# A small language-model tower on one core: weight splits placed elsewhere, variance ahead of scaling, sequences embedded and restored within the steps

## The chip, the core and the metric

One core of a Trainium2 chip runs the whole program. The metric is device microseconds from one launch, median of several runs; less is better. Engines run their own instruction streams in order and wait for each other through semaphores: TensorE (PE) multiplies, VectorE (DVE) and ScalarE (ACT) work elementwise, GpSimd (POOL) too, SyncE (SP) issues most transfers.

## What is computed

Eight sequences of 256 tokens, 256 channels, float32 throughout:

```python
h = take(weight * ((mask_u < 0.9) / 0.9), ids)     # embedding with a dropout mask
h = h + causal_attention(norm(h))                  # 16 heads of 64, rotary; W_Q, W_K, W_V, W_O, biases
x = norm(h)
for layer in range(6):
    x = x + local_attention(shift_tokens(x))       # window 64, l2 norms and rotary with scales; Wqkv, Wo
    t = layernorm(shift_tokens(x))                 # shift: upper half of the channels one token later
    a, gate = split(t @ W1 + b1)                   # hidden 682
    x = x + (a * gelu(gate)) @ W2 + b2
out = h + x
```

The kernel keeps h (after the attention) in `hT` (stored to `kept` in device memory and loaded again at the end as `hb`) and the tower's x in `xT`, both with channels on partitions. Products that need more than TensorE's short float32 are made of three: each weight W is split into Wh (rounded) and Wl = W - Wh, each input x into xsh and xsl, and xsh Wh + xsh Wl + xsl Wh is summed.

## The kernel before

**Before the steps.** GpSimd gathers 128 rows at a time by indirect transfers from both tables for all sequences (line 1690). For each sequence VectorE masks and multiplies (L1540, L1543), sums (L1545) and centres (L1548); ScalarE squares with an accumulated sum (L1122); VectorE takes the inverse root by a Newton chain of 11 small instructions (`newton`, L1156 to L1161) and scales (L1556); TensorE turns the product and the normalised rows (L814, L803), and ScalarE copies them to `hT` (L1124) and `xT` (L1111). Only then do the steps begin.

**The steps.** `bodies` lists them; each step works on up to four sequences at once: the projections of one (`b.q`), the attention of the one ahead of it (`b.a`), the layer norm and FFN's first half of the next (`b.f`), and the FFN's second half of the last (`b.d`). Eight global steps come first (causal attention), then 48 local steps, six layers of eight sequences, then three closing steps without projections. The order of every engine's work within a step is written by hand in `global_step` and `local_step` (GpSimd: `body`). The first two global steps and the first local one of every layer are written out, the middle ones are loops.

A step has twelve projection chunks (`project`), evacuated by ScalarE (`evac_chunk`); eight of them are rotated: VectorE multiplies by cosines and sines (`rotate`, L1284, L1288), GpSimd adds (`add_turned`, L1595), and in local steps scales by the l2 norms (`norms` L1604, `scale_qk` L1616). The attention has four units: turn queries and keys (`turn_qk`), evacuate them (`evac_q`, `evac_k`), `scores`, row maxima on VectorE (`maxima`, L1227), exponentials on ScalarE (`exps`, L927), scaling by the inverse sums on VectorE (`scale_p`, L1266, L1269), turning (`turn_ps`, L550), `values`, `evac_o`, `out_project`. The norm is `ln_mean`, `centre`, `squares`, `ln_var`, `variance` (L1311), `ln_turn` (L620), `root` (VectorE copies, GpSimd takes a power, L1587), `ln_spread`, `normalise`, and in local steps `affine` (L1330) and `normal_rest` (copy xnh L1168, rest xnl L1339), for which the FFN's first product `up` (L645) waits. `gate_biases` copies six columns to bG (L1168). `add_ffn` (L1388) adds the FFN's result and frees the bank A1.

**Weight splits.** Next layer's query, key and value weights come in six parts (`CUTS`). ScalarE rounds a part (`cut_qkv`, L882), GpSimd subtracts (L1624): three parts in the last step of a layer, three in the first step of the next. `cut_wo` (L958, L1632) stands in the second step, `cut_w1` on ScalarE and GpSimd (four subtractions, L1638) at the end of the second step. `layer_tables` (L1189, L1193) multiplies the rotary tables by the q and k scales in a layer's first step.

**The end.** After the last step, `restore` takes the eight sequences in turn: VectorE adds hb and xT (L1576), TensorE turns (L832), ScalarE copies (L1135), SyncE stores.

## Time and profile before

| | |
|---|---|
| runs | 3364.24, 3364.34, 3364.39 us; median 3364.34 |
| profiled execution | 3368.2 us, span 3366.4 |
| busy | PE 3179.6 us (94%), DVE 2749.1 (82%), ACT 2306.5 (69%), POOL 1823.5 (54%) |
| chain that ended last | PE 61%, DVE 16%, ACT 11%, issue 10% |

In rows of windows the columns are the stretch, its length, the busy time (and instructions) of PE, PEld (weight loads), DVE, ACT and POOL, the granted clock, the share of the DMA engines and GB/s.

Busy shares are averages over stages with different limits; the timeline of a stage, with the idle time ahead of an instruction and what ended it, says what the stage waits for. In rows of the timeline the columns are start (us from the span's start), duration, engine, line, operation, out<-in with shapes, count, and in brackets the idle time of the engine before it with its releaser.

### The profile page before, as it was taken

Reading aid. Unit: us, or ns where it says so; the run is one execution under the profiler, and the core shown is the slowest. Engines: PE = TensorE matmul, PEld = TensorE weight load, DVE = VectorE, ACT = ScalarE, POOL = GpSimd, SP = SyncE. Lnnn points to the kernel's source line nnn. Section 1 sums busy time; section 2 is a strip of 40 time slices with the busy share of each in tenths; the row PEclk is TensorE's granted clock in tenths of the full one; section 3 lists DMA queues with packets and bytes.
Section 4 is the critical chain, followed back from the end, with each engine's and each line's share of the span. In section 5 each row is a group of like instructions: output and inputs, shape, how many; then the busy total and the mean of one; then the engine's idle time right before and its main releaser. Section 6 shows DMA issues by size and latency. Waiting matters only on the chain.

```text
span 3366.4 us, 86707 instructions
## 1 busy us (share of the span) xinstructions
PE 3179.6 (94%) x28608; PEld 2753.8 (82%) x28608; DVE 2749.1 (82%) x8032; ACT 2306.5 (69%) x6773; POOL 1823.5 (54%) x1101
## 2 busy tenths in 40 slices
PE   3899998899999999999999999999999999999997
PEld 2777777788888888888888888888888888888886
DVE  6787878888888888888888888888888888888874
ACT  2566667767677767677676767676776768676763
POOL 5311124755567565666555675656665556755550
PEclk9999999999999999999999999999999999999998
DMA  4000011000010000100000110001000001100001
GB/s 116 4 5 6 4 35 48 1 1 0 7 37 31 10 0 0 43 14 27 1 0 13 31 33 8 0 0 43 14 27 1 0 7 37 35 6 0 0 0 51
DMA packets 45098, 58.79 MB, mean 17 GB/s; under 512 B 15632, under 2 KB 32012, under 8 KB 44696
## 3 DMA queue, kind: packets, MB, share of 16 engines
q1 hardware_dynamic: 43288, 51.11, 4.9%
q0 software_dynamic: 1536, 4.20, 0.5%
q8 instruction: 151, 2.47, 0.3%
q14 instruction: 123, 1.01, 0.1%
HBM read 51.10 MB, written 4.19 MB: 16 GB/s over the span
## 4 chain that ended last, share of the span: by engine, by line
PE 61%; DVE 16%; ACT 11%; issue 10%; ACTq 0%; DMA 0%; DVEq 0%; POOL 0%; POOLq 0%; SPq 0%
PE A L657 7%; PE A L478 7%; PE A L480 6%; PE A L479 6%; PE T L498 4%; PE O L570 3%; PE S L525 3%; PE T L550 3%; DVE t L1288 3%; ACT Pr L927 3%; PE S L593 3%; PE S L595 3%; PE S L596 3%; DVE Pr L1266 2%; DVE qr L1284 2%
## 5 line engine op out<-in xcount | busy, mean ns | idle before, releaser
L1595 POOL TENSOR_TENSOR qr<-qr,t 128x512 f32<-128x512 f32 x448 | 604.0, 1349 | 960.5 <-DVE t L1288 960.5
L927 ACT ACTIVATE Pr<-Pr,nm 128x128 f32<-128x128 f32 x1536 | 594.5, 388 | 253.1 <-DVE nm L1227 252.6
L478 PE MATMUL A<-Wh,xsh 128*128 128x512 f32 x1344 | 581.0, 432 | 11.0 <-DVE xT L1388 9.9
L479 PE MATMUL A<-Wl,xsh 128*128 128x512 f32 x1344 | 534.7, 398 | 0.0
L480 PE MATMUL A<-Wh,xsl 128*128 128x512 f32 x1344 | 534.4, 398 | 0.0
L1604 POOL TENSOR_TENSOR rn<-ssq,minus_half 128x32 f32<-128x32 f32 x96 | 520.7, 5424 | 0.0
L1616 POOL TENSOR_TENSOR qr<-qr,rn 128x512 f32<-128x512 f32 x384 | 446.5, 1192 | 7.5
L1266 DVE TENSOR_TENSOR Pr<-Pr,rr 128x512 f32<-128x512 f32 x448 | 434.8, 1010 | 7.7
L1227 DVE CUSTOM_DVE_ANT_0 Pr<-S,mk 128x128 f32<-128x128 f32 x1792 | 402.3, 283 | 22.2 <-issue 21.9
L1288 DVE TENSOR_TENSOR t<-raw,tab 128x512 f32<-128x512 f32 x448 | 404.8, 903 | 0.0
L1284 DVE TENSOR_TENSOR qr<-raw,tab 128x512 f32<-128x512 f32 x448 | 367.4, 820 | 9.4 <-ACT raw L860 9.3
L937 ACT ACTIVATE PT<-T 128x512 f32<-128x512 f32 x448 | 245.9, 597 | 172.4 <-PE T L550 171.1
L859 ACT ACTIVATE sq<-A 128x512 f32<-128x512 f32 x384 | 225.8, 588 | 155.8 <-PE A L480 148.5
L478 PEld LDWEIGHTS A<-Wh,xsh 128*128 128x128 f32 x1344 | 255.1, 190 | 75.8 <-issue 17.6
L1587 POOL TENSOR_TENSOR ry<-rt,minus_half 128x2 f32<-128x2 f32 x56 | 39.0, 697 | 503.7 <-DVE rt L1168 503.7
L480 PEld LDWEIGHTS A<-Wh,xsl 128*128 128x128 f32 x1344 | 255.3, 190 | 61.0
L570 PE MATMUL O<-PT,V 128*64 128x128 f32 x1792 | 284.3, 296 | 16.5 <-ACT PT L937 16.5
L860 ACT ACTIVATE raw<-A 128x512 f32<-128x512 f32 x448 | 262.8, 588 | 44.5 <-PE A L480 38.1
L479 PEld LDWEIGHTS A<-Wl,xsh 128*128 128x128 f32 x1344 | 255.8, 190 | 41.7
L927 ACT ACTIVATION_READ_ACCUMULATOR Pr<-Pr,nm 128x1 f32 x1536 | 287.4, 187 | 0.0
L550 PE MATMUL T<-idf,Pr 128*128 128x128 f32 x1792 | 239.8, 275 | 28.7 <-DVE Pr L1266 14.5
L657 PE MATMUL A<-G,W 128*128 128x256 f32 x1152 | 266.0, 381 | 0.7 <-DVE G L1349 0.7
(160 smaller groups left out, 8593.2 us busy)
## 6 DMA issues: line engine op xcount, KB each, us to landing
Wraw<-in_l_wqkv SPq DMA_DIRECT2D x72, 256.0 KB, 3.0
W1raw<-in_l_w SPq DMA_DIRECT2D x6, 1408.0 KB, 6.0
Wo<-in_l_wo SPq DMA_DIRECT2D x6, 1024.0 KB, 5.6
W<-in_l_w SPq DMA_DIRECT2D x6, 640.0 KB
kept<-hT SPq DMA_DIRECT2D x8, 256.0 KB, 2.5
qr<-kept SPq DMA_DIRECT2D x1, 2048.0 KB, 7.8
tab<-in_tab_l SPq DMA_DIRECT2D x6, 256.0 KB, 3.3
Wraw<-in_wq SPq DMA_DIRECT2D x4, 256.0 KB, 5.8
```

Source lines behind the costliest of these rows:

```text
L478: mm(ps[:, :], xsh[:, k, toks], Wh[:, k, kind, cols], start=(k == 0 and b.q.kind == "L"), stop=False)
L479: mm(ps[:, :], xsh[:, k, toks], Wl[:, k, kind, cols], start=False, stop=False)
L480: last = mm(ps[:, :], xsl[:, k, toks], Wh[:, k, kind, cols], start=False, stop=(k == KD - 1))
L657: last = mm(A[1][:, o * SEQ:(o + 1) * SEQ], W2[:, m, o * P:(o + 1) * P], G[:, m, :], start=(m == 0), stop=(m == MT - 1))
L927: last = f(x, x, ACT.Exp, bias=nm[:, u % 2, i:i + 1], scale=-1.0, accum_out=rs[:, u % 2, i:i + 1])
L1227: return v.tensor_tensor_reduce(to, of, mask, -1.0, 3e38, ALU.add, ALU.min, least_to)
L1266: v.tensor_tensor(x, x, r[:, :, a, :, None].to_broadcast((P, 2, TT, P)), ALU.mult).then_inc(v_p, 1)
L1284: v.tensor_tensor(qr[:, t, kind, half * HALF:(half + 1) * HALF].rearrange("p (h d) -> p h d", d=DH), r.rearrange("p (h d) -> p h d", d=DH) ...
L1288: v.tensor_tensor(t2[:, slot % 2, :].rearrange("p (h x d) -> p h x d", x=2, d=32), r.rearrange("p (h x d) -> p h x d", x=2, d=32)[:, :, :: ...
L1595: p.tensor_tensor(chunk(slot), chunk(slot), t2[:, slot % 2, :], ALU.add).then_inc(g_add, 1)
L1604: p.tensor_tensor(rn[:, half, :], ssq[:, half, :], minus_half[:, 0:1].to_broadcast((P, 4 * 8)), ALU.pow).then_inc(g_rn, 1)
L1616: p.tensor_tensor(x, x, rn[:, half, i * 8:(i + 1) * 8, None].to_broadcast((P, 8, DH)), ALU.mult).then_inc(g_rot, 1)
```

## The change

- **Embedding in the steps.** Buffers for one sequence (`gwb`, `gub`). Sequence 0 is embedded ahead of the steps; sequence s + 1 in global step s: centred on VectorE, squared on ScalarE, its inverse root by a power on GpSimd (`embed_root`), scaled on VectorE, turned on TensorE, copied by ScalarE. GpSimd gathers sequence s + 2 towards the end of global step s. The Newton chain goes. All global steps are written out, without a loop.
- **First weights.** Four of the six first splits stand ahead of the steps, on GpSimd one ahead of the first input's split and three behind it, two in the first step (GpSimd: behind a gather).
- **Restoring in the closing step** that has an FFN's first half: seven sequences there, in four buffers; one at the end.
- **Global steps.** `variance` ahead of `scale_p(b, 0)`; `project(b, 3)` ahead of `turn_ps(b, 0)`.
- **Layer changes.** Splits of parts at other places on ScalarE and GpSimd; `cut_wo` on GpSimd behind two adds instead of three; W1 split by columns (768 that `up` reads first, then 640) instead of by rows, on ScalarE in the second step behind its last probabilities and on GpSimd in the third step, the first half behind a wait for the scaling of unit 0; `layer_tables` ahead of the row maxima of unit 0.

The diff, cut to its core:

```diff
+W1CUTS = (slice(FULL, W1N), slice(0, FULL))
...
-            with eng.Fori(3, SEQS - 1) as s:
+            for s in range(3, SEQS):
                 g(s, s - 1, s - 2)
-            g(SEQS - 1, SEQS - 2, SEQS - 3)
...
 # TensorE, up
+                if slot in (0, 3):
+                    pe.wait_ge(g_w1l, 2 * b.f.layer + 1 + slot // 3)
 # TensorE, global_step
+                project(b, 3)
                 turn_ps(b, 0)
-                project(b, 3)
...
                 values(b, 2)
+                if embeds(b):
+                    embed(b.q.seq + 1)
+                    turn_norm(b.q.seq + 1)
 # ScalarE, before the steps
-            pairs(act, embed)
...
+            cut_qkv(0, 0)
+            cut_qkv(0, 1)
+            embed_squares(0)
+            keep_embedded(0)
+            cut_qkv(0, 2)
+            cut_qkv(0, 3)
+            keep_norm(0)
 # ScalarE, cut_w1
-                for k in range(KD):
-                    f(W1h[:, k, :], W1raw[:, k, :], ACT.Copy).then_inc(a_w1h, 1)
+                f(W1h[:, :, W1CUTS[i]], W1raw[:, :, W1CUTS[i]], ACT.Copy).then_inc(a_w1h, 1)
 # VectorE
+            def embed_centred(s):
+                dve.wait_ge(gathered, 64 * (s + 1))
...
+            def embed_variance(s):
+                dve.wait_ge(a_esq, s + 1)
...
+            def embed_normalised(s):
+                dve.wait_ge(g_eroot, s + 1)
...
 # VectorE, global_step
                 evac_k(b, 0)
+                if embeds(b) and b.f:
+                    embed_centred(b.q.seq + 1)
+                if b.q.kind == "L":
+                    layer_tables(b)
                 maxima(b, 0)
...
                 rotate(b, 0)
-                scale_p(b, 0)
                 if b.f:
                     variance(b)
+                scale_p(b, 0)
+                if embeds(b) and b.f is None:
+                    embed_centred(b.q.seq + 1)
...
                 rotate(b, 2)
+                if embeds(b):
+                    embed_variance(b.q.seq + 1)
                 scale_p(b, 1)
...
                 maxima(b, 2)
+                if embeds(b):
+                    embed_normalised(b.q.seq + 1)
                 evac_q(b, 3)
 # VectorE, local_step
                     take_rest(b)
+                if first and b.q.kind == "L":
+                    layer_tables(b)
                 if b.a:
                     maxima(b, 0)
                     evac_k(b, 1)
+                if closing(b):
+                    for s in range(4):
+                        restore(s)
...
                     variance(b)
-                if first and b.q.kind == "L":
-                    layer_tables(b)
 # GpSimd, body
+                if third:
+                    pool.wait_ge(v_p, part(b, 0, 2))
+                    cut_w1(b, 0)
                 if b.f:
                     root(b)
                 if b.q:
-                    for slot in range(3):
-                        add_turned(b, slot)
+                    add_turned(b, 0)
+                    add_turned(b, 1)
+                if third:
+                    cut_w1(b, 1)
                 if b.a and isinstance(b.a.seq, int) and b.a.seq == 0:
                     cut_wo(b)
-                if b.q:
-                    add_turned(b, 3)
                 if start and b.a:
                     cut_qkv(*later[0])
                     cut_qkv(*later[1])
                 if b.q:
+                    add_turned(b, 2)
+                if later and (b.a or not start):
+                    cut_qkv(*later[2 if start else 0])
+                if b.q:
+                    add_turned(b, 3)
...
                     scale_qk(b, (0, 1, 2, 3))
                 if later and not start:
-                    cut_qkv(*later[0])
+                    cut_qkv(*later[1])
+                if b.a and embeds(b):
+                    embed_root(b.q.seq + 1)
...
                     add_turned(b, 7)
+                if embeds(b) and b.q.seq + 2 < SEQS:
+                    gather(b.q.seq + 2)
 # GpSimd, before the steps
+            gather(0)
+            cut_qkv(0, 0)
             pool.wait_ge(zeroed, 5)
+            embed_root(0)
+            pool.wait_ge(v_xs, 1)
+            for i in range(1, 4):
+                cut_qkv(0, i)
             bodies(pool, body)
```

On ScalarE, in a layer's last step the three roundings now follow `evac_chunk(4)`, the warm-up of the exponential's table, and `evac_p(2)` (before: that warm-up, `evac_p(2)`, `evac_o(3)`); in its first step the second and third follow `evac_p(0)` and `evac_o(0)` (before: `evac_o(0)` and `exps(2)`).

## Rows read from the trace of the kernel before

**Rows 1.** Windows: a global step, a local step, four steps around a layer change

```profile
332.62:390.58 57.96, 53.73 (x482) 44.96 (x481) 45.10 (x170) 36.81 (x130) 10.90 (x9) 1.00 0.01 5
797.00:853.30 56.30, 55.97 (x516) 49.24 (x515) 47.29 (x136) 39.95 (x118) 31.46 (x20) 1.00 0.00 0
...
1369.10:1605.00 235.90, 226.43 (x2057) 196.76 (x2056) 196.14 (x546) 170.06 (x479) 154.67 (x89) 1.00 0.10 30
```

**Rows 2.** Timeline of the start: first gather to first projection

```profile
6.66 0.95 POOL L1690 DMA_INDIRECT gu<-in_emb_u,idx  x1 [0.30 <-issue]
...
11.31 0.43 DVE L1540 TENSOR_SCALAR gu<-gu 128x512 f32<-128x512 f32 x1 [1.33 <-DMA gu<-in_emb_u,idx]
...
25.23 0.58 ACT L1111 ACTIVATE xT<-T 128x512 f32<-128x512 f32 x1
...
73.05 0.76 PE L476 MATMUL A<-bias,pick 128*128 128x512 f32 x1 [9.51 <-DVE xsl L1175]
```

**Rows 3.** Timeline: first rotary add, second step's first projection

```profile
80.80 1.68 POOL L1595 TENSOR_TENSOR qr<-qr,t 128x512 f32<-128x512 f32 x1 [0.63 <-DVE t L1288]
...
99.14 0.47 PE L476 MATMUL A<-bias,pick 128*128 128x512 f32 x1 [1.50 <-DVE xsl L1175]
```

**Rows 4.** Timeline of a steady global step (332.62 to 390.58)

```profile
338.27 0.06 DVE L1224 MEMSET gate<- 128x1 f32 x1 [2.79 <-PE S L525]
...
345.70 1.30 DVE L1266 TENSOR_TENSOR Pr<-Pr,rr 128x512 f32<-128x512 f32 x2
...
347.99 0.44 PE L620 MATMUL O<-idf,sqF 128*128 128x128 f32 x2 [1.43 <-DVE sqF L1311]
348.27 1.04 PE L550 MATMUL T<-idf,Pr 128*128 128x128 f32 x8
...
359.16 1.26 PE L550 MATMUL T<-idf,Pr 128*128 128x128 f32 x8 [0.68 <-DVE Pr L1266]
...
367.60 1.13 PE L533 MATMUL S<-kT,qz 128*128 128x128 f32 x8 [0.36 <-DVE kT L1217]
...
383.97 1.28 POOL L1595 TENSOR_TENSOR qr<-qr,t 128x512 f32<-128x512 f32 x1 [1.23 <-DVE t L1288]
```

**Rows 5.** Timeline: VectorE beside GpSimd's subtractions (second global, third local step)

```profile
120.16 4.30 DVE L1266 TENSOR_TENSOR Pr<-Pr,rr 128x512 f32<-128x512 f32 x2
...
121.12 5.54 POOL L1632 TENSOR_TENSOR Wol<-Wo,Woh 128x1024 fp32r<-128x1024 f32 x2
...
1558.57 0.86 DVE L1168 TENSOR_SCALAR bG<-par 128x6 f32 x1
```

**Rows 6.** TensorE's waits in the four steps: us, times, longest

```profile
PE T L550 <- DVE kT L1217: 1.8, 1, 1.8
...
PE A L478 <- DVE xT L1388: 1.6, 1, 1.6
...
PE T L550 <- DVE Pr L1266: 1.1, 2, 0.7
```

**Rows 7.** Timeline, a layer's first step: third split, tables, rotary work

```profile
1434.34 2.36 POOL L1624 TENSOR_TENSOR Wl<-Wraw,Wh 128x1024 fp32r<-128x1024 f32 x1
...
1440.14 0.28 DVE L1189 TENSOR_TENSOR tab<-tab,qks 128x128 f32<-128x128 f32 x1
...
1441.41 0.69 DVE L1279 TENSOR_REDUCE ssq<-sq 128x8 f32<-128x512 f32 x1 [0.24 <-DVE tab L1193]
```

**Rows 8.** Timeline, that step: normalised input's rest, FFN's first product

```profile
1450.15 0.69 DVE L1339 TENSOR_TENSOR xnl<-xf,xnh 128x512 fp32r<-128x512 f32 x1
...
1450.99 0.36 PE L645 MATMUL S<-xnh,W1h 128*128 128x256 f32 x1
```

**Rows 9.** Timeline of the end: closing step, last sum, last copy

```profile
3322.42 0.75 DVE L1306 TENSOR_TENSOR xf<-xT,O 128x256 f32<-128x256 f32 x2 [2.77 <-PE O L606]
...
3350.56 0.88 DVE L1388 SCALAR_TENSOR_TENSOR xT<-A,par,xT 128x256 f32<-128x256 f32 x2 [7.29 <-PE A L657]
...
3362.43 0.60 ACT L1135 ACTIVATE t<-T 128x512 f32<-128x512 f32 x1
```

More of the change, by code:

```diff
@@ L51 @@
 UP_BANK = (2, 1, 0, 2, 2, 2)
-N_NEWTON = 11
 N_LN = 4
@@ L345, in residual, with embeds, closing @@
             return xT[:, k, ds(s, 1), 1 - k:SEQ + 1 - k]
+        def embeds(b):
+            return b.q is not None and b.q.kind == "G" and b.q.seq < SEQS - 1
+        def closing(b):
+            return b.q is None and b.a is None and b.f is not None
         def next_cuts(b):
@@ L1008, in global_step @@
                 evac_o(b, 1)
-                if start:
-                    cut_qkv(*later[2])
                 evac_chunk(b, 6)
@@ L1030, in local_step @@
                 second = b.q is not None and b.q.kind == "L" and isinstance(b.q.seq, int) and b.q.seq == 1
-                if b.a is None and start:
-                    for x in later:
-                        cut_qkv(*x)
                 if b.a:
@@ L1037, in local_step @@
                     take_input(b)
+                if b.a is None and start:
+                    for x in later[4:]:
+                        cut_qkv(*x)
                 if start and b.a:
@@ L1053, in local_step @@
                     evac_p(b, 0)
+                if start and b.a:
+                    cut_qkv(*later[1])
+                if b.a:
                     exps(b, 1)
@@ L1058, in local_step @@
                     warm_table(b, 0, ACT.Gelu)
+                if closing(b):
+                    for s in range(4):
+                        restore(s)
                 if b.q:
                     evac_chunk(b, 4)
+                if later and not start:
+                    cut_qkv(*later[0])
                 if b.a:
@@ L1074, in local_step @@
                 if later and not start:
-                    cut_qkv(*later[0])
+                    cut_qkv(*later[1])
                 if b.a:
                     exps(b, 2)
-                if start and b.a:
-                    cut_qkv(*later[2])
                 if b.q:
@@ L1099, in local_step @@
                     evac_p(b, 3)
+                if second:
+                    cut_w1(b, 0)
+                if b.a:
                     evac_o(b, 3)
-                if later and not start:
-                    cut_qkv(*later[2])
+                if second:
+                    cut_w1(b, 1)
                 if b.q:
@@ L1453, in local_step @@
                     evac_k(b, 1)
+                if closing(b):
+                    for s in range(4):
+                        restore(s)
                 if b.f:
@@ L1583, in _, with gather, embed_root @@
             p = nc.gpsimd
+            def gather(s):
+                pool.wait_ge(pe_e, s)
+                pool.wait_ge(pe_n, s)
+                for t in range(TT):
+                    i = s * TT + t
+                    for table, to in ((emb_w, gwb), (emb_u, gub)):
+                        p.indirect_dma_start(out=to[:, t, :], out_offset=None, in_=table[:, :],
+                                             in_offset=bass.IndirectOffsetOnAxis(ap=idx[:, i:i + 1], axis=0)
+                                             ).then_inc(gathered, 16)
+            def embed_root(s):
+                pool.wait_ge(v_root, s + 1)
+                p.tensor_tensor(ery[:, :], evar[:, :], minus_half[:, 0:1].to_broadcast((P, TT)), ALU.pow).then_inc(g_eroot, 1)
             def root(b):
@@ L1645, in body @@
                 start = b.q is not None and isinstance(b.q.seq, int) and b.q.seq == 0
-                second = b.q is not None and b.q.kind == "L" and isinstance(b.q.seq, int) and b.q.seq == 1
+                third = b.q is not None and b.q.kind == "L" and isinstance(b.q.seq, int) and b.q.seq == 2
+                if b.a is None and embeds(b):
+                    gather(b.q.seq + 1)
                 if start and b.a is None:
-                    for x in later:
+                    for x in later[4:]:
                         cut_qkv(*x)
+                if third:
+                    pool.wait_ge(v_p, part(b, 0, 2))
+                    cut_w1(b, 0)
                 if b.f:
```

300 lines of the change are left out of this document (143 added, 157 removed).

## The prediction, made before the changed kernel was timed

> **What bounds the kernel now.** I read the stretches first [rows 1]. A steady local step takes 56.30 us, with TensorE busy for 55.97: nothing can make it shorter here. A steady global step takes 57.96 with 53.73 busy. The four steps around a layer change take 235.90, which is 10.7 over four steady ones. Before the first projection, which starts at 73.05, TensorE only turns embeddings. So there are three places with something to win: the start, the layer changes (five of them between local layers), and the end.
>
> Then the timeline of each. At the start [rows 2] the first sequence's gather has landed at 11.31, its finished input is copied at 25.23 to 25.81, but the first projection starts at 73.05, because all eight sequences are embedded first. In a global step [rows 4] VectorE waits 2.79 us for the scores, and from there runs without a gap worth naming until the second unit's probabilities are scaled; TensorE waits 1.43 for the variance, then 0.68 for the scaled probabilities, later 0.36 for keys. At layer changes [rows 6] TensorE waits for evacuated keys (1.8), for the FFN's result (1.6), for scaled probabilities (1.1 in two waits), besides some waits under 1 us. The reader should see in [rows 5] why: while GpSimd subtracts a weight split, a VectorE instruction that reads two operands from SBUF stands still. Two scalings of Pr took 4.30 instead of the 1.30 of [rows 4], beside two subtractions of 2.77 each; and a 128x6 copy of gate biases took 0.86.
>
> **Embedding moved into the steps: the start.** Before, the first projection starts at 73.05. After, only sequence 0 stands ahead. From its gather's landing to its copied input took 14.5 us [rows 2], interleaved with another sequence and with a Newton chain of 12 small instructions, which the change replaces by one power on GpSimd. The bound above is 14.5, below some 8 (the four VectorE instructions that start at 11.31, 2.5 us by the 0.43 of the first and the 0.65 of a 128x512 scaling, and then a squaring, a scaling, four transposes and a copy). ScalarE now also has weight splits in this chain that wait for their loads, so I take 9.5, and 1.5 for the input's own split: first projection at 11.3 + 11 = 22.3 (bounds 20 and 27).
>
> Then GpSimd is what the first step waits for. It is moved past a good deal: after the input's split come three weight subtractions (2.36 each, [rows 7]), the next sequence's gather, four issues of 0.95 plus 0.30 idle [rows 2], and two more subtractions, all ahead of the first rotary add. 22.1 + 7.1 + 5.0 + 4.7 = 39. Before, from the first add at 80.80 to the second step's first projection at 99.14 passed 18.3 us [rows 3]. The second sequence's centring (four VectorE instructions, 2.5 us) and its scaling, transposes and copy, which the second step's input now waits for, add 3.2. So the second step projects at 39 + 21.5 = 60.5 instead of 99.14: **-38.6**, bounds -34 and -42.
>
> **The end.** Before, the last FFN's sum ends at 3351.4 and eight restorations follow [rows 9]. After, seven of them lie in the closing step that still has an FFN to do: VectorE has 2.77 us idle ahead of its centring there, room for the first four, and TensorE and ScalarE wait in that step for VectorE's normalised input. Cover gone, a restoration is 0.65 on VectorE. What remains is one: 0.65 to 0.7 on VectorE, about 0.6 for four transposes, 0.60 for a copy, 0.3 between them, and the 3.4 us from the last copy's end (3363.0) to the end of the span. That is 5.6 instead of 15.0: **-9.4**, bounds -8 and -10.
>
> **What the embedding costs inside a step.** Eight more transposes: 1.04 for eight [rows 4], at a place where TensorE has no gap: +1.04. The centring stands in VectorE's wait of 2.79 and costs nothing if its gather has landed; that gather is issued on GpSimd after the last rotary add (at 385.25, 52.6 into the step); its four issues take 5.0, the last one lands 4.65 after it starts [rows 2], and so some 3 us into the next step, about where VectorE's wait begins. Cover gone, it costs up to 2.6. The scaling (0.65) and the small variance (0.2) stand in VectorE's unbroken stretch, ahead of keys for which TensorE already waits 0.36: +0.85. ScalarE's squares and two copies have gaps. So 1.04 + 0.85 = 1.9 in five steps (2 to 6, counted from 0), **+9.7** with a little for the copies (bounds +5 and +17). In step 1 the centring has no such gap, but the subtraction of Wo, which held the scalings of Pr there by 3.0 us ([rows 5], L1632), moves to where the row maxima run. So 2.5 + 0.85 + 1.04 against 3.0: +1.4, and as its two instructions may still meet the small minima between the maxima, -2 to +4; I take **+1.5**.
>
> **Variance ahead of scaling.** It removes TensorE's wait of 1.43 in seven steps, and I cost it at nothing. VectorE's work between the scores and the scaled probabilities of unit 1 is the same in another order; TensorE arrives 1.4 us earlier at turn_ps of unit 1 and waits there for 2.1 instead of 0.68. Below: -1.4 each, if that stretch had slack. The third projection, moved ahead of turn_ps, goes the same way. The unrolled loop of global steps shows no wait at its turns, so nothing.
>
> **The first local layer.** Its first step is still a global one, so the tables' scaling (1.3 us, [rows 7]) falls into the wait of 2.79, and GpSimd has nothing from the step ahead to collide with; -1.3. Wo's and W1's splits move as at a layer change, below. -6 to +3, I take **-2**.
>
> **Layer changes, five.** Four steps each.
> Last step of a layer: the first split now waits for ScalarE's half, and so comes after the scaling of unit 1; the second takes the old place of the first; the collision with the scaling of unit 3 goes, and with it up to 0.7 of the 1.1 (the longest of its two waits). ScalarE does two of its splits, not one, ahead of unit 2's exponentials. Bounds -1.5 and +0.8: 0.
> First step: the tables' scaling moves from behind the variance to ahead of the row maxima. There GpSimd is busy with the last four query/key scalings and then the third split, 2.36 us, from 1434.34 [rows 7]. The six table instructions read two SBUF operands; the row maxima, the exponentials, the scaling, the FFN's sum, and so TensorE's second projection, which in the third step already waits 1.6 for that sum, are queued behind them. Without a collision they cost 1.27 from the first to what follows, of which half may come back, as the rotary work behind the old place starts earlier: +0.7. With one, the split's 2.36 and a part of a scaling on top, up to +3.7. The row at 1434.34 lies just behind where they would stand: +2.5. The other three splits move ahead of the third add; they leave the rest of the 1.1 (0.4) and some waits on ScalarE, and may hold the normalised input's copy and rest, for which the FFN's first projection waits with 0.15 us of slack [rows 8]: -1 to +1.3, I take 0.
> Second step: Wo's subtraction leaves the scaling of unit 1 (1.8) and meets the same copy and rest: between -1.8 and 0, I take -0.5.
> Third step: W1's subtraction waits for the scaling of unit 0, so the wait of 1.6 goes; behind it the gate biases' copy (held there before too, 0.86 in [rows 5]) stands held for up to 3.5 us (1536 columns at 2.36 per 1024) with the variance queued behind it, and the second half of W1 meets the copy and rest. -1.6 to +1: 0.
> Sum +2.0 a change, **+10** (bounds -26 and +34).
>
> The Trainium skill ("SBUF — State Buffer", section "Who interferes with whom") says that copies and tensor_scalar in a two-port mode, and instructions with two SBUF inputs, are blocked for the whole GpSimd instruction; the 0.86 of a 128x6 copy agrees. By that rule, the new places are not free either, which is the second rival.
>
> **Sum.** -38.6 - 9.4 + 9.7 + 1.5 - 2 + 10 = -28.8. The profiled execution took 3368.2 (span 3366.4 and 1.8 around it), 3.9 over the median; from the median 3364.3 I get 3335.5, say **3336**.
>
> **Rivals.**
> Splits stand clear. If the new places meet no waiting work, each change loses the waits of 1.8, 1.6 and 1.1 instead of adding 2.0: -22.5 in place of +10, time 3303. For it: GpSimd has idle time behind the third add. Against: TensorE needs the normalised input 0.15 us after it is there.
> Collisions in full. Tables +3.7, the splits +1.3, the rest of the four steps +0.4: 5.4 a change, +27 in place of +10: 3353. For it: [rows 5].
> Reordering pays. 1.43 in seven steps, 10 us: 3326. Against: VectorE's unbroken stretch.
> Slower. In a layer's first step every one of the six table instructions waits behind one of GpSimd's five queued (four of 512 columns, some 1.2 each by half a split, one of 2.36), 7.1 in all with what comes back taken off 6.2; with 3.1 from the other splits 9.3 a change, +46.5 in place of +10: 3372. It decides from 7.8 us a change upward. For it: two scalings alternated one by one with two subtractions. Against: GpSimd's queue is half done when the tables come.
>
> **Chances.** Forecast 0.45, splits clear 0.25, collisions in full 0.20, reordering pays 0.05, slower 0.05. The range goes from 3300 to 3359, over the rivals on both sides. This kernel's measurement can tell 0.2%, 6.7 us: faster by more 0.90, within it 0.05, slower 0.05.
>
> **What would show it.** First projection near 22 and the second step's near 60; the first rotary add at 39, behind two splits; TensorE's wait at turn_ps of unit 1 in a global step grown from 0.68 to 2.1 while that for the variance is gone, steps 2 to 6 at 59.9; 5.6 us from the last FFN's sum to the end; in a layer's first step, maxima that follow the input's rest only after 2 to 4 us, with the tables between. Wrong: a second step that starts after 68; global steps of 58 or less; layer changes (four steps) under 230 or over 250.

## The result and the profile after

The changed kernel takes 3357.5 us (median of 20 runs) against 3364.9 for the kernel before in the same runs: a ratio of 0.9978, with a 95% interval of 0.9971 to 0.9985. It is faster, by 7.4 us and not by the forecast 28.8. The profiled execution took 3359.6 us with a span of 3357.8, which is 8.6 under the span of before. All sums below are made between these two spans. Line numbers in this part are those of the kernel whose rows are shown.

The start and the end came as forecast. Timeline of the changed kernel's start:

```profile
22.60 0.77 PE L482 MATMUL A<-bias,pick 128*128 128x512 f32 x1 [2.34 <-DVE xsl L1208]
...
35.64 4.64 POOL L1690 TENSOR_TENSOR Wl<-Wraw,Wh 128x1024 fp32r<-128x1024 f32 x2
40.23 2.47 POOL L1661 TENSOR_TENSOR qr<-qr,t 128x512 f32<-128x512 f32 x2
...
44.00 0.79 PE L482 MATMUL A<-bias,pick 128*128 128x512 f32 x1 [8.97 <-ACT raw L887]
...
60.82 0.47 PE L482 MATMUL A<-bias,pick 128*128 128x512 f32 x1 [0.94 <-DVE xsl L1208]
```

The first projection starts at 22.60 [rows 2: 73.05]. Then TensorE waits 8.97 us, because on GpSimd three splits, a gather and two more splits, which end at 40.3, stand ahead of the first rotary add; the second step projects at 60.82 [rows 3: 99.14], 38.3 earlier. At the end, timeline of the same kernel:

```profile
3352.09 0.88 DVE L1421 SCALAR_TENSOR_TENSOR xT<-A,par,xT 128x256 f32<-128x256 f32 x2 [5.60 <-PE A L664]
...
3354.50 0.60 ACT L1027 ACTIVATE t<-T 128x512 f32<-128x512 f32 x1 [7.46 <-PE T L675]
```

The last FFN sum ends at 3352.97, 4.8 us ahead of the end of the span, and a single restoration follows it.

Of what was gained there, some 48 us, nearly 40 were spent in between. Windows of a global step, of the four steps around the change from local layer 1 to 2, and of 6 us in two layers' first steps (the number behind the five busy times is the granted clock of TensorE, 1.00 for 2.4 GHz):

```profile
237.76:296.72 58.96, 54.67 (x490) 45.81 (x489) 47.56 (x176) 38.24 (x136) 15.46 (x14) 1.00 0.05 15
1348.76:1591.78 243.02, 229.13 (x2058) 199.74 (x2057) 203.19 (x547) 169.89 (x480) 151.16 (x87) 0.99 0.09 29
...
951.00:957.00 6.00, 4.74 (x14) 3.34 (x15) 4.74 (x11) 2.60 (x7) 0.00 (x0) 0.72 0.00 0
...
1420.20:1426.20 6.00, 5.26 (x18) 4.25 (x19) 4.53 (x11) 2.73 (x6) 0.78 (x2) 0.72 0.00 0
```

A global step grew from 57.96 to 58.96 [rows 1]; the four steps of this layer change grew from 235.90 to 243.02. TensorE's waits in those four steps (total, times, longest) show what came for what went:

```profile
PE S L652 <- DVE xnl L1372: 5.8, 3, 2.5
PE O L619 <- ACT sqF L1009: 2.2, 1, 2.2
PE O L576 <- ACT PT L983: 1.5, 5, 0.4
PE O L626 <- DVE sqF L1344: 1.3, 1, 1.3
PE S L534 <- DVE kT L1250: 1.0, 1, 1.0
```

The waits for evacuated keys (1.8), for the FFN's sum (1.6) and for scaled probabilities (1.1) of [rows 6] are gone, as the change means them to be; one for keys at another place (1.0, line 534) is new. Beside that TensorE waits 5.8 us in three steps for the normalised input's rest (xnl) and 3.5 us for squares and variance. TensorE's busy time is also 2.7 us longer than in [rows 1], and the mean granted clock of the four steps is 0.99 where it was 1.00.

Where the waits start is seen on VectorE and GpSimd in the first step of a layer (timeline of local layer 1's first step, which begins at 939.24):

```profile
940.71 4.12 POOL L1682 TENSOR_TENSOR qr<-qr,rn 128x512 f32<-128x512 f32 x4
944.78 2.40 POOL L1690 TENSOR_TENSOR Wl<-Wraw,Wh 128x1024 fp32r<-128x1024 f32 x1
...
941.63 0.29 DVE L1222 TENSOR_TENSOR tab<-tab,qks 128x128 f32<-128x128 f32 x1 [0.89 <-DMA qks<-in_l_qk_scale]
941.84 2.07 DVE L1226 TENSOR_TENSOR tab<-tab,qks 128x64 f32<-128x64 f32 x2
943.83 1.14 DVE L1222 TENSOR_TENSOR tab<-tab,qks 128x128 f32<-128x128 f32 x1
944.89 2.50 DVE L1226 TENSOR_TENSOR tab<-tab,qks 128x64 f32<-128x64 f32 x2
947.65 0.06 DVE L1257 MEMSET gate<- 128x1 f32 x1 [0.25 <-DVE tab L1226]
...
952.26 0.97 PE L619 MATMUL O<-sqF,onesN 128*128 128x256 f32 x3 [3.65 <-ACT sqF L1009]
...
961.45 4.75 POOL L1690 TENSOR_TENSOR Wl<-Wraw,Wh 128x1024 fp32r<-128x1024 f32 x2
...
962.06 0.28 DVE L1260 CUSTOM_DVE_ANT_0 Pr<-S,mk 128x128 f32<-128x128 f32 x1
...
962.70 3.66 DVE L1363 TENSOR_SCALAR xf<-xf,par 128x256 f32<-128x256 f32 x2
966.50 0.43 DVE L1201 TENSOR_SCALAR xnh<-xf 128x512 fp32r<-128x512 f32 x1
966.96 0.69 DVE L1372 TENSOR_TENSOR xnl<-xf,xnh 128x512 fp32r<-128x512 f32 x1
...
967.80 0.36 PE L652 MATMUL S<-xnh,W1h 128*128 128x256 f32 x1 [2.00 <-DVE xnl L1372]
```

The six table instructions last from 941.63 to 947.39, 5.76 us, where they took 1.27 up to what follows in [rows 7]. Four of the six stand still: three take 1.07 to 1.14 each beside GpSimd's scalings, one takes 2.37 beside its split, and the first and the last take 0.29 and 0.21. The row maxima start 8.4 us into the step, where before they started at 3.8, so the exponentials are late, and the squares queued behind them on ScalarE; TensorE waits 3.65 for those, and then has part of the next microseconds at the lower of its two clocks (0.72 in the window of 951 to 957). Twenty microseconds on, the two splits at 961.45 hold the layer norm's scale and shift ("affine", xf<-xf,par) for 3.66 us, the FFN's first projection waits 2.00. The row maxima at 962.06 read PSUM, and run beside the same splits at their usual pace.

Windows of this whole first step, before (first row) and as changed, separate waiting from clock:

```profile
967.71:1027.14 59.43, 57.22 (x516) 49.15 (x515) 49.49 (x142) 42.92 (x122) 41.15 (x24) 1.00 0.03 11
939.24:1003.56 64.32, 58.28 (x516) 50.02 (x515) 54.87 (x142) 42.79 (x122) 40.69 (x24) 0.97 0.03 10
```

TensorE is idle for 6.0 us instead of 2.2, and busy 1.1 us longer with the same 516 instructions, at a mean granted clock of 0.97. On average of the five first steps its idle time grows by 3.8 us and its busy time by 1.4.

### The profile page after: what moved, and what is told of

It reads as the page before. It is cut to its first block and busy times, and to the rows that moved or that the text cites. A ratio compares the mean times of both kernels' runs of the same rounds, so it can differ in the third digit from the quotient of the medians.

```text
span 3357.8 us, 85882 instructions
## 1 busy us (share of the span) xinstructions
PE 3176.1 (95%) x28608; PEld 2759.5 (82%) x28608; DVE 2752.1 (82%) x7944; ACT 2301.9 (69%) x6773; POOL 1809.0 (54%) x1097
## 3 DMA queue, kind: packets, MB, share of 16 engines
q0 software_dynamic: 1536, 4.20, 0.4%
## 5 line engine op out<-in xcount | busy, mean ns | idle before, releaser
L1661 POOL TENSOR_TENSOR qr<-qr,t 128x512 f32<-128x512 f32 x448 | 595.2, 1329 | 946.9 <-DVE t L1321 946.9
L1321 DVE TENSOR_TENSOR t<-raw,tab 128x512 f32<-128x512 f32 x448 | 396.2, 884 | 9.2 <-POOL qr L1661 9.2
L1299 DVE TENSOR_TENSOR Pr<-Pr,rr 128x512 f32<-128x512 f32 x448 | 384.9, 899 | 7.7
L1312 DVE TENSOR_REDUCE ssq<-sq 128x8 f32<-128x512 f32 x384 | 260.0, 677 | 8.5 <-ACT raw L887 4.4
```

The source lines that it names most:

```text
L1299: v.tensor_tensor(x, x, r[:, :, a, :, None].to_broadcast((P, 2, TT, P)), ALU.mult).then_inc(v_p, 1)
L1321: v.tensor_tensor(t2[:, slot % 2, :].rearrange("p (h x d) -> p h x d", x=2, d=32), r.rearrange("p (h x d) -> p h x d", x=2, d=32)[:, :, :: ...
L1661: p.tensor_tensor(chunk(slot), chunk(slot), t2[:, slot % 2, :], ALU.add).then_inc(g_add, 1)
```

## The experiments

Each kernel is the changed one with the edit shown. A table of this layer change, in us from the start of ScalarE's copy of a step's input to the next step's, is read together with the runs' times:

| kernel | last step | first | second | third | four steps |
|---|---|---|---|---|---|
| before | 60.2 | 59.2 | 60.0 | 56.7 | 236.1 |
| changed | 59.4 | 65.0 | 59.1 | 59.4 | 243.0 |
| tables_back | 59.4 | 61.5 | 60.5 | 59.4 | 240.8 |
| third_behind_tables | 59.5 | 61.9 | 59.0 | 59.4 | 239.8 |
| start_splits_back | 59.5 | 62.7 | 60.4 | 59.4 | 242.1 |
| tables_and_start_back | 59.2 | 59.1 | 60.4 | 59.4 | 238.2 |
| w1_back | 59.3 | 64.0 | 60.4 | 61.1 | 244.8 |
| wait_for_rest | 59.7 | 66.2 | 61.6 | 61.9 | 249.5 |
| w1_in_pieces | 59.5 | 64.0 | 60.4 | 58.4 | 242.3 |
| old_split_places | 61.1 | 58.9 | 58.3 | 58.2 | 236.6 |
| wo_behind_fourth | 59.6 | 58.8 | 56.6 | 59.4 | 234.4 |
| wo_and_w1_clear | 59.7 | 58.9 | 56.6 | 56.5 | 231.8 |

A second step of 60.4 instead of 59.1 has the same instructions and waits, and a stretch of lowered clock (a mean of 0.97 over the step, below). The row of before has one more oddity: the boundary is ScalarE's copy and not TensorE's work, and of the FFN's products A<-G,W, 24 a step, 31 fall into its second step and 17 into its third, where the changed kernel has 24 and 24. So second and third step are compared with before only as a sum.

**tables_back.** VectorE, local step:

```diff
                 if b.q:
                     take_rest(b)
-                if first and b.q.kind == "L":
-                    layer_tables(b)
                 if b.a:
                     maxima(b, 0)
...
                 if b.f:
                     variance(b)
+                if first and b.q.kind == "L":
+                    layer_tables(b)
```

> The changed kernel (3357.5 us) with one thing undone: in local steps the tables' scaling stands behind the variance again, and the row maxima come first. Theory (the tables' two-operand instructions stand still beside GpSimd's four scalings and third split, 5.8 us instead of 1.0, and everything behind them on VectorE is late by 4.6): the maxima of a layer's first step start 3.8 us into it instead of 8.4, that step falls from 64.2 to about 60.7, 5 x 3.5 = 17 off, so 3340. Rival (TensorE's slack covers the late maxima; the step's loss comes from the splits behind the second rotary add): first steps stay above 63, time within 4 us of 3357.

Measured: 3347.7 us, ratio to before 0.9948 (0.9935 to 0.9962), 9.8 off. The maxima start 3.8 us into the step, as expected, but a layer's first step only falls to 61.4 on average of the five, not 60.7: TensorE arrives earlier at the FFN's projection and now waits 2.7 for the normalised input there instead of 2.0. So the theory has the place right and the size too large: of its 17 us the five first steps give 14.6 in the trace, as part of the gain is taken by the other collision. Why the time falls by 9.8 only was not followed further.

**third_behind_tables.** GpSimd:

```diff
+                if start and b.a:
+                    pool.wait_ge(v_tab, b.q.layer + 1)
+                    cut_qkv(b.q.layer + 1, 2)
                 if b.f:
                     root(b)
...
-                if later and not start:
-                    cut_qkv(*later[2])
```

> The changed kernel with the tables where they are, ahead of the maxima, but GpSimd's third split of a layer change moved from the end of the last step to behind the tables (it waits for them). It tests the collision itself. Theory: without the split beside them the tables take 5.8 - 2.4 = about 3.4 (the four scalings still alternate with them), the split then runs beside the maxima, which it does not hold, and the first step falls by about 2.4: 5 x 2.4 = 12 off, 3345. Rival (the tables are late by their load or by ScalarE, not by GpSimd): tables still take over 5 us, no change. Another rival: the split now holds the scaling of the first unit's probabilities, which begins about 4 us behind the tables, and half of the gain is lost, 3351.

Measured: 3344.9 us, 0.9935 (0.9921 to 0.9948), 12.6 off. Timeline of VectorE in the same first step:

```profile
942.89 1.18 DVE L1222 TENSOR_TENSOR tab<-tab,qks 128x128 f32<-128x128 f32 x1 [0.98 <-DMA qks<-in_l_qk_scale]
943.98 2.06 DVE L1226 TENSOR_TENSOR tab<-tab,qks 128x64 f32<-128x64 f32 x2
945.97 0.28 DVE L1222 TENSOR_TENSOR tab<-tab,qks 128x128 f32<-128x128 f32 x1
946.17 0.35 DVE L1226 TENSOR_TENSOR tab<-tab,qks 128x64 f32<-128x64 f32 x2
```

The three instructions beside scalings are held, the three behind them take 0.28 and 0.35 us: 3.63 for all six instead of 5.76. Nothing was moved on VectorE here, only GpSimd's split beside it; that makes the split the cause of this part.

**start_splits_back.** On GpSimd (and likewise on ScalarE, which makes the first halves):

```diff
-                if start and b.a:
-                    cut_qkv(*later[0])
-                    cut_qkv(*later[1])
                 if b.q:
                     add_turned(b, 2)
-                if later and (b.a or not start):
-                    cut_qkv(*later[2 if start else 0])
+                if later and not start:
+                    cut_qkv(*later[0])
                 if b.q:
                     add_turned(b, 3)
+                if start and b.a:
+                    cut_qkv(*later[0])
+                    cut_qkv(*later[1])
...
                     add_turned(b, 4)
+                if start and b.a:
+                    cut_qkv(*later[2])
```

> The changed kernel with the three splits of a layer's first step back in their old places on GpSimd and ScalarE (two behind the fourth rotary add, one behind the fifth). Theory (the two splits behind the second add hold the copy and rest of the normalised input, 3.7 us instead of 0.7, and TensorE's first FFN projection waits 2.0): that wait falls below 0.3, the first step from 64.2 to about 62, 5 x 2 and 1 to 2 from the first local layer: 11 off, 3346. Rival (VectorE is late by then anyway because of the tables, and the splits only use that time, so that they hold the scalings at the old place instead): no change, within 3 us of 3357.

Measured: 3347.9 us, 0.9947 (0.9933 to 0.9960), 9.6 off; 4.4 of it in the first local layer's first step, and about 1.3 in each of the others. Affine takes 0.73 again. The wait for the rest went from three of these four steps to two.

**tables_and_start_back**, both edits.

> The changed kernel with the tables and the three splits of the first step both in their old places (each alone took 10 us off). Theory (the two losses lie on one chain of the first step and partly cover each other, so that together they give back more than alone; a layer's first step is then 59.4 as before the change, not 64.2, and has no stretch of lowered clock): 5 x 4.9 and 4.4 in the first local layer = 29 off, 3329. Rival (they add): 20 off, 3338. Rival (they overlap, and what is late is late for another reason): 12 off, 3345.

Measured: 3329.8 us, 0.9899 (0.9883 to 0.9915), 27.7 off. The first step is 58.9 on average, slightly better than before the change. The two collisions lie on one chain and partly cover each other: with either one left, the other's gain is partly eaten.

**w1_back.** GpSimd:

```diff
-                if third:
-                    pool.wait_ge(v_p, part(b, 0, 2))
-                    cut_w1(b, 0)
...
-                if third:
-                    cut_w1(b, 1)
...
                     cut_qkv(*later[2])
+                if second:
+                    cut_w1(b, 0)
+                    cut_w1(b, 1)
```

> The changed kernel with both halves of W1's split (still by columns) at the end of the second step on GpSimd, as before the change. Theory (the two waits of 1.3 and 1.24 in the third step come from the halves beside the gate biases' copy and beside the normalised input's rest; the old place costs one wait of 1.6): the third step falls from 59.4 to about 57, the scaling of the first unit's probabilities is held 1.8 again; 5 x 2 = 10 off, 3347. Rival (what is held merely changes place): within 3 us of 3357.

Measured: 3369.4 us, 1.0012 (1.0003 to 1.0021), 12 us more. The two waits that the theory names, for the variance (1.3) and for the rest in the third step (1.2), did go, but it had the price of the old place wrong. Timeline of the third step of local layer 1, GpSimd, VectorE and TensorE, and (second fence) VectorE there before the change:

```profile
1070.63 6.76 POOL L1702 TENSOR_TENSOR W1l<-W1raw,W1h 128x1536 fp32r<-128x1536 f32 x2
...
1073.00 4.94 DVE L1299 TENSOR_TENSOR Pr<-Pr,rr 128x512 f32<-128x512 f32 x2
...
1078.78 0.49 PE L484 MATMUL A<-Wh,xsh 128*128 128x512 f32 x1 [3.14 <-DVE xT L1421]
```

```profile
1093.35 3.12 DVE L1266 TENSOR_TENSOR Pr<-Pr,rr 128x512 f32<-128x512 f32 x2
```

Before the change the same split stood there in four smaller instructions, the two scalings took 3.12 (second fence), and TensorE waited 1.6 for the FFN's sum; with two long ones they take 4.94 (1.30 in [rows 4], with nothing beside them) and the wait is 3.14. With four pieces at this place again, old_split_places below waits 1.6. So not the place alone counts but the length of the one GpSimd instruction that a VectorE instruction meets.

**wait_for_rest.** GpSimd, ahead of the splits behind the second add:

```diff
+                if b.f and b.a and (third or isinstance(b.a.seq, int) and b.a.seq == 0 or start):
+                    pool.wait_ge(v_xn, b.n_ln + 1)
                 if third:
                     cut_w1(b, 1)
```

> The changed kernel, where GpSimd's splits behind the second rotary add (two of Wqkv in a layer's first step, Wo in the second, the second half of W1 in the third) wait until the normalised input's rest is there. Theory (the three waits of TensorE for that rest, 2.0, 2.6 and 1.2, are the collision with affine, copy and rest): these waits vanish; the splits now run beside a rotary product and the scaling of unit 1, so that keys and scaled probabilities come up to 2 later each, and some 3 of the 5.8 are won: 5 x 3 = 15 off, 3342. Rival (the collision is as dear at the new place as at the old): new waits for keys or probabilities of the same size, within 4 us of 3357.

Measured: 3390.9 us, 1.0081 (1.0066 to 1.0095), 33 us more. The waits for the rest did vanish; what came is in the timeline of local layer 1's second step (VectorE, GpSimd, TensorE):

```profile
1026.77 2.60 DVE L1317 TENSOR_TENSOR qr<-raw,tab 128x512 f32<-128x512 f32 x1
1029.29 2.83 DVE L1321 TENSOR_TENSOR t<-raw,tab 128x512 f32<-128x512 f32 x1
...
1026.42 5.15 POOL L1698 TENSOR_TENSOR Wol<-Wo,Woh 128x1024 fp32r<-128x1024 f32 x2 [3.40 <-DVE xnl L1372]
...
1033.29 0.58 PE L652 MATMUL A<-xnh,W1h 128*128 128x256 f32 x1 [3.73 <-ACT raw L887]
```

The two rotary products, 0.68 each when undisturbed, take 2.60 and 2.83, one split each. ScalarE's evacuation of the next projection needs the buffer that they read, TensorE needs the PSUM bank that it evacuates: 3.73 us, more than the 2.5 that were saved. The next free moment on VectorE is not a free place; both my theory and its rival had the price too low.

**w1_in_pieces.**

```diff
-                p.tensor_tensor(W1l[:, :, W1CUTS[i]], W1raw[:, :, W1CUTS[i]], W1h[:, :, W1CUTS[i]].bitcast(f32),
-                                ALU.subtract).then_inc(g_w1l, 1)
+                for k in range(KD):
+                    last = p.tensor_tensor(W1l[:, k, W1CUTS[i]], W1raw[:, k, W1CUTS[i]], W1h[:, k, W1CUTS[i]].bitcast(f32),
+                                           ALU.subtract)
+                last.then_inc(g_w1l, 1)
```

> The changed kernel with each half of W1's split in two instructions, one for each row block (768 and 640 columns a partition instead of 1536 and 1280), at the same places. Theory (a VectorE instruction stands still for the rest of the one GpSimd instruction that runs, then goes ahead of the next): the gate biases' copy takes 1.5 to 1.8 instead of 3.0, TensorE's wait of 1.3 behind it goes, the third step falls from 59.4 to about 58.1: 6 off, 3351. Rival (VectorE stands still until GpSimd has no more queued): the copy stays at 3.0, no change.

Measured: 3355.5 us, 0.9975 (0.9965 to 0.9984), not told apart from the changed kernel by time. In the trace the third step falls by 1.0 of the expected 1.3; the second step had its stretch of lowered clock in four layers of this execution and in two of the changed kernel's. The gate biases' copy shows the mechanism (VectorE in the third step, here and, second fence, in the changed kernel):

```profile
1073.29 1.33 DVE L1201 TENSOR_SCALAR bG<-par 128x6 f32 x1
...
1075.46 1.48 DVE L1317 TENSOR_TENSOR qr<-raw,tab 128x512 f32<-128x512 f32 x1
```

```profile
1073.56 2.96 DVE L1201 TENSOR_SCALAR bG<-par 128x6 f32 x1
```

The copy waits for the piece under way, 1.33 instead of 2.96, and goes ahead of the second piece; that one then holds the rotary product, 1.48 instead of 0.68.

**variance_back**, in global steps:

```diff
                 rotate(b, 0)
+                scale_p(b, 0)
                 if b.f:
                     variance(b)
-                scale_p(b, 0)
```

> The changed kernel with the variance behind the scaling of unit 0 again in the global steps, all else as changed. Theory (VectorE has the same work in another order there, so TensorE's wait only moves between the variance and the scaled probabilities of unit 1): global steps stay at 59.0, time within 3 us of 3357; TensorE's wait of 1.4 at the variance is back, and the one for unit 1 falls by as much. Rival (the reordering pays): global steps longer by up to 1.4, 7 x 1.4 = 10 more, 3367.

Measured: 3361.5 us, 0.9990 (0.9981 to 0.9999), 4 us more, which the two intervals hardly tell apart; the trace does. TensorE's waits in one global step of this kernel, and in the changed one (second fence):

```profile
PE O L626 <- DVE sqF L1344: 1.6, 1, 1.6
...
PE T L556 <- DVE Pr L1299: 1.0, 1, 1.0
```

```profile
PE T L556 <- DVE Pr L1299: 1.4, 1, 1.4
```

Steps without a lowered clock take 59.6 here and 59.0 as changed. So the wait for the variance mostly moves, as the theory says, but the sum of the two waits is 2.6 here and 1.4 there. Half of the difference comes back in a wait ahead of the scores (0.6 here, 1.1 there), so the reordering is worth 0.6 a step, less than the rival's 1.4.

**old_split_places.** The edits of tables_back and start_splits_back; Wo's split behind the third add, the last step's first two behind the first scalings and behind the sixth add; W1 behind the second step's last scalings, by rows:

```diff
+                for k in range(KD):
+                    for c in (slice(0, W1N // 2), slice(W1N // 2, W1N)):
+                        last = p.tensor_tensor(W1l[:, k, c], W1raw[:, k, c], W1h[:, k, c].bitcast(f32), ALU.subtract)
+                last.then_inc(g_w1l, 2)
```

> The changed kernel with GpSimd's splits of the layer changes all in their old places (W1 at the end of the second step in four instructions of 768 columns, by rows; the last step's two splits behind the first scalings and behind the sixth add), and with the local steps' tables behind the variance; embedding, restoration and the variance's place as changed. It asks what the embedding part alone is worth. Theory (the start's 38, the end's 10, and the global steps' +7, come through whole; layer changes are as before the change): 3364 - 38 - 10 + 7 = 3323. Rival (the new start or end shifts something that the layer changes pay for): 3340 or more.

Measured: 3330.3 us, 0.9899 (0.9884 to 0.9914). TensorE's waits in the four steps are those of [rows 6] again:

```profile
PE T L556 <- DVE kT L1250: 1.8, 1, 1.8
PE A L484 <- DVE xT L1421: 1.6, 1, 1.6
...
PE T L556 <- DVE Pr L1299: 1.1, 2, 0.7
```

So the embedding part, the restoration and the variance's place with it, gives 33 us, and the new places of splits and tables cost 27. Of what it misses of the expectation, its trace shows 2.3 in step 1 (64.3 against 62.0 before; 60.6 as changed, so there Wo's split is better off at the new place) and 4.7 in the five layer changes, whose last step is 1.1 us longer than before on average, and the other three together 0.2 shorter. That last step, in which ScalarE's roundings stand where the change put them, was not followed up.

**wo_behind_fourth**, on tables_and_start_back; GpSimd, local layers:

```diff
-                if b.a and isinstance(b.a.seq, int) and b.a.seq == 0:
+                if b.a and b.a.kind == "G" and isinstance(b.a.seq, int) and b.a.seq == 0:
                     cut_wo(b)
...
                 if b.q:
                     add_turned(b, 3)
+                if b.a and b.a.kind == "L" and isinstance(b.a.seq, int) and b.a.seq == 0:
+                    cut_wo(b)
```

> The kernel with tables and first-step splits in their old places (3329.8), and Wo's split of the second step behind the fourth rotary add, where the first step's two splits stand. Theory (a split costs nothing where VectorE has row maxima, products read from PSUM, or waits to do; in the second step that is so from 31 to 36 us, while behind the second add it holds affine for 3.7): TensorE's wait of 2.5 for the normalised input goes, and with it the stretch of lowered clock that follows in these steps (granted 0.97); the second step falls from 60.4 to 57.5, 5 x 2.9 = 14 off, 3315. Rival (GpSimd's norms and scalings are then 4.7 late, and the next step's keys or queries wait for them): half of it or less, 3322 to 3330.

Measured: 3310.9 us, 0.9847 (0.9833 to 0.9860), 18.9 off. The second step falls to 56.6, 0.3 over a steady step, and its lowered clock is gone.

**wo_and_w1_clear**, on top of it (`cut_w1` subtracts the row blocks that it is given, one instruction each):

```diff
                 if third:
+                    cut_w1(b, 0, (0,))
                     pool.wait_ge(v_p, part(b, 0, 2))
-                    cut_w1(b, 0)
+                    cut_w1(b, 0, (1,))
...
-                if third:
-                    cut_w1(b, 1)
...
                     add_turned(b, 2)
+                if third:
+                    pool.wait_ge(v_p, part(b, 1, 2))
+                    cut_w1(b, 1)
```

> The same, and W1's split in four instructions by rows, put one by one where VectorE reads PSUM or looks for maxima: the first ahead of the scaling of unit 0 in the third step, the second behind it, the other two behind the scaling of unit 1 (third rotary add). Theory: the two waits of TensorE in the third step (1.3 behind the gate biases' copy, 1.2 for the normalised input) go down to 0.3 at most, third step from 59.4 to about 57; 5 x 2.4 = 12 off what wo_behind_fourth gives, 3303. Rival (the first piece meets the scaling of unit 0, which then is 1.0 late, with the FFN's sum behind it): 58.5 as with pieces alone, 3311.

Measured: 3296.8 us, 0.9801 (0.9787 to 0.9814), 14.2 off. Window and waits of the four steps:

```profile
1332.39:1564.22 231.83, 226.16 (x2058) 197.06 (x2057) 192.01 (x547) 169.88 (x480) 153.18 (x89) 1.00 0.10 31
```

```profile
PE O L576 <- ACT PT L983: 2.1, 6, 0.6
PE T L504 <- issue: 1.3, 1, 1.3
PE O L633 <- POOL ry L1653: 0.5, 1, 0.5
```

No wait for keys, for the FFN's sum, for probabilities scaled in the third step or for the rest is left, and GpSimd is busy nearly as long as before (153.18 against 154.67 in [rows 1]). The work has not become less; it stands elsewhere.

**last_global_back**, on top of that: the last global step's first two splits behind the fourth and the sixth rotary add.

```diff
+                last_global = later and not start and b.q.kind == "G"
-                if later and not start:
+                if later and not start and not last_global:
                     cut_qkv(*later[0])
...
-                    cut_qkv(*later[1])
+                    cut_qkv(*later[0 if last_global else 1])
...
+                if last_global:
+                    cut_qkv(*later[1])
```

> wo_and_w1_clear (3296.8), with the first two splits of the last global step, which the change moved behind the third add and ahead of the fifth, back behind the fourth and the sixth. Theory (at the new places they stand beside the scaling of units 1 and 2; TensorE waits 0.9 and 2.1 for those): that step falls from 60.7 to 57.8, 2.9 off, 3294. Rival (the later splits make the first local step, which needs those weights, late): that step grows from 65.2 by as much, no change.

Measured: 3293.4 us, 0.9785 (0.9772 to 0.9799). That step falls from 60.7 to 57.8, and the first local step stays at 65.3. This kernel beats both, the changed one by 64 us.

## Why the prediction came out as it did

The sign of the whole was right, and so were the signs of the start, the end, global steps 2 to 6 and the layer changes; two small terms, step 1 and the first local layer, came out the other way. The size was off by 21 us, 19.5 of them at the layer changes. Term by term, by the same step starts in both traces:

- The start: -38.6 forecast, -38.1 measured, with each of its stations (22.3, 39 and 60.5 forecast; 22.60, 40.23, 60.82).
- The end: -9.4 forecast, -10.1 measured: from the last FFN sum to the end of the span 15.0 became 4.8 (forecast 5.6).
- Global steps 2 to 6: +9.7 forecast, +6.8 measured. Without a lowered clock they take 59.0, not 59.9. variance_back tells why: the embedding, with the third projection's new place, costs 1.7 a step (59.65 against 57.96), near the forecast 1.9, while the variance's place, costed at nothing, gives back 0.6.
- Step 1: +1.5 forecast, -1.4 measured. By old_split_places, where Wo's split is back at the scalings, its new place was worth between 2.5 and 3.7 there: 64.3, at a mean granted clock of 0.92, against 60.6 to 61.8 in the runs that have it at the new place. So the forecast 3.0 may well be right, and what was too high is then the price of the embedding in this step; no run separates it.
- The last global step: no term in the sum; +2.7. Two splits moved beside the scalings of units 1 and 2, for which TensorE waits 0.9 and 2.1. last_global_back shows it.
- First local layer: -2 forecast, +1.6 measured over its three steps. Its first step is 69.7 with the three splits at the new place and 65.3 at the old one.
- **The layer changes**: +10 forecast, +29.5 measured over five. This is the step that failed. Averaged over the five, a layer's first step grew by 5.2 (64.3; forecast +2.5 for the tables and 0 for the other splits), the second and third together by 1.2 (forecast -0.5), and the last fell by 0.5 (forecast 0).

That adds up to -9.0, and with 0.4 from the other steps to the -8.6 between the spans. It is the rival that had collisions in full, at 5.4 a change: 5.9 were measured, and 3357.5 us against its 3353. That the total lies so near to that rival is in part luck: global steps 1 to 6 came out 5.8 below the forecast, the last global step and the first local layer 6.3 above it, and these cancel.

Three things were wrong inside that failed step. First, the splits behind the second add were costed at 0 between -1 and +1.3, although the prediction itself named the 0.15 us of slack of [rows 8]: what stands there is affine, and that it would be held for 3.7 was in no row of before. By tables_back, which leaves only these splits at the new place, they cost 2.5 a first step (61.4 against 58.9 with neither). Second, the tables' +2.5 lay between no collision (+0.7) and one with the split and a part of a scaling (+3.7); four of the six instructions were held, 4.5 us more in all, and by start_splits_back the tables alone cost 4.1 (63.0 against 58.9). Together the two cost 5.4, less than their sum, as they partly cover each other. Third, TensorE's clock had no term: of a first step's 5.2, 1.4 is longer busy time for the same work. In the four steps shown TensorE was busy 2.7 us longer, at 0.99, and waited 4.4 us longer.

In the second and third step the price was missed in the same way: the waits of [rows 6] went, but splits at the new places brought waits of 2.5 and 1.2 for the rest and of 1.3 for the variance, where the forecast had the gains and the new waits cancel. wo_behind_fourth and wo_and_w1_clear, which move only these splits, bring the two steps down to 56.6 and 56.5.

The Trainium skill ("SBUF — State Buffer", section "Who interferes with whom") says that whoever issues first has the shared ports for the whole instruction. By that rule the price is set by the GpSimd instruction's length; the runs agree, 2.96 for a copy of 6 columns beside 1536 subtracted and 1.33 beside 768.

Left open: what makes TensorE's clock fall. That it is the wait ahead of it is argued from the order of the rows, not shown: of the changed kernel's five second steps, all with the same waits (2.5 or 2.6 for the rest), two ran at 0.97 and three at 1.00.

## What to carry to other kernels

Work that is moved off one collision lands beside other work, so price the new place by what the other engine runs there, instruction by instruction, and not by whether that engine has slack on average. Here the places that proved free were those where VectorE read PSUM, looked for maxima or waited: with Wo's split behind the fourth rotary add a second step takes 56.6, 0.3 over a steady one, with the same split behind the second add 60.4, the lowered clock included. Where no free place is long enough, cut the long instruction into pieces and place them one by one: cutting alone gave 1.0 in the third step (w1_in_pieces), cutting and placing 2.9 (wo_and_w1_clear).

## What the runs showed of the hardware that was not expected

- An instruction with one block of 128x256 from SBUF and two columns of parameters (affine) stood still beside GpSimd's subtractions as those with two blocks do: 3.66 for two, and 0.73 where nothing ran beside them. Maxima over scores in PSUM kept their pace beside the same subtractions, 0.28 or 0.29 each.
- VectorE and GpSimd took turns, one instruction each: two rotary products of 0.68 took 2.60 and 2.83 beside two subtractions of some 2.5.
- The clock also fell in steps that had the same instructions and no new wait: one global step of the changed kernel took 60.2 at a mean granted clock of 0.97, its neighbours 59.0 at 1.00. Which step it was differed from kernel to kernel.
